# Attention scores of the next batch ahead of the last group of sums, and x ahead of the adjacency tiles

## The edit

On VectorE `attend_lists` is split in two, `attend_scores` and `attend_tops`. Both now run for the next batch inside the aggregation of the present one: the scores in front of the sixth group of sums, the rest behind that group and the key search that follows it. TensorE's product of the quarter maxima (`share_tops`) goes from between two adjacency tiles to the end of the period before. ScalarE's exponentials stand behind one eviction of a transposed adjacency tile in place of three. The messages of the second layer get another buffer (`sq`), so that `prod` is free for the scores. SyncE issues the load of x in front of the four adjacency tiles and the store of y, no longer behind them.

```diff
--- before.py
+++ after.py
@@ -130,7 +130,6 @@
 
         sent_rest = prod[:, 0:2 * T * FW].rearrange("p (k t w) -> p k t w", k=2, t=T)
         sent_rest_upper = upper(sent_rest)
-        messages = prod[:, SN * F:SN * F + T * F].rearrange("p (t f) -> p t f", t=T)
         score = sb("score", [P, AS * HEADS])
         lrelu = sb("lrelu", [P, AS * HEADS])
         row_top = sb("row_top", [P, T * HEADS])
@@ -153,6 +152,7 @@
         work = sb("work", [P, 3, T, F])
         u, uc, sq = work[:, 0], work[:, 1], work[:, 2]
         from_list = sq
+        messages = sq
         stat = sb("stat", [P, 4, T])
 
         last_stat = sb("last_stat", [P, 5, T])
@@ -446,11 +446,11 @@
                     load_adj(next_b, range(4 + EARLY, T))
                 load_residual(b)
                 if after_next:
+                    load_x(after_next)
                     load_adj(after_next, range(4))
                 if b.j:
                     store_y(batches[b.j - 1])
                 if after_next:
-                    load_x(after_next)
                     write_table(after_next)
                     load_adj(after_next, range(4, 4 + EARLY))
 
@@ -651,11 +651,9 @@
                 if t % 2 == 1:
                     last.then_inc(keys_ps_ready, 1)
 
-            def extract(b, tiles, between=None):
+            def extract(b, tiles):
 
                 for t in tiles:
-                    if between and t == tiles[0] + 3:
-                        between()
                     transpose_tile(b, t)
                     if t > tiles[0]:
                         keys_of_tile(b, t - 1)
@@ -835,9 +833,7 @@
 
             def period(b, next_b, after_next):
                 if next_b:
-                    extract(next_b, range(EARLY, T), lambda: share_tops(b))
-                else:
-                    share_tops(b)
+                    extract(next_b, range(EARLY, T))
                 sum_quarters(b)
                 return_states(b)
                 if next_b:
@@ -851,6 +847,8 @@
                 else:
                     for g in range(KG):
                         aggregate(b, g)
+                if next_b:
+                    share_tops(next_b)
 
             batch0, batch1 = batches[:2]
             project(batch0)
@@ -859,6 +857,7 @@
             forward_rows(batch0)
             project(batch1)
             extract(batch1, range(EARLY))
+            share_tops(batch0)
             pipeline(period)
 
 
@@ -968,10 +967,10 @@
 
             def period(b, next_b, after_next):
                 if next_b:
-                    copy_adjT(next_b, range(EARLY, EARLY + 3))
+                    copy_adjT(next_b, (EARLY,))
                 exponentials(b)
                 if next_b:
-                    copy_adjT(next_b, range(EARLY + 3, T))
+                    copy_adjT(next_b, range(EARLY + 1, T))
                 if b.j:
                     last_deviation(batches[b.j - 1])
                 factors(b)
@@ -1228,7 +1227,7 @@
                 s.after(a)
                 score_sums(0, SN)
 
-            def attend_lists(b):
+            def attend_scores(b):
                 s = Steps(dve, attend_step, STEPS_ATTEND * b.j)
                 dve.wait_ge(lists_loaded, 16 * (GROUPS * GS + LS + QS) * (b.j + 1))
                 products(b, SN, SG, G0, L0)
@@ -1261,13 +1260,15 @@
                 s.after(a_long)
                 dve.tensor_tensor(per_head(score, SG, SL), per_head(lrelu, SG, SL),
                                   state[:, GROUPS, TOP:SW].unsqueeze(1).broadcast_to([P, LS, HEADS]), ALU.subtract)
+                return s
+
+            def attend_tops(b, s):
                 dve.wait_ge(tops_ps_ready, b.j + 1)
                 a = s(dve.tensor_reduce(shared_top[:, :], tops_ps.rearrange("p q h -> p h q"), X, ALU.max))
                 s.after(a)
                 dve.tensor_tensor(per_head(score, SL, AS), per_head(lrelu, SL, AS),
                                   shared_top[:, :].unsqueeze(1).broadcast_to([P, QS, HEADS]), ALU.subtract
                                   ).then_inc(exp_in_ready, 1)
-                return s
 
             def list_states(b, s):
                 dve.wait_ge(exp_ready, b.j + 1)
@@ -1535,7 +1536,7 @@
 
             def period(b, next_b, after_next):
 
-                attend = attend_lists(b)
+                attend = attends[b.j]
                 if next_b:
                     take_keys(next_b, (3,))
                 list_states(b, attend)
@@ -1577,9 +1578,13 @@
                 aggregate(b, range(3, 5))
                 if after_next:
                     take_keys(after_next, (1,))
+                if next_b:
+                    attends.append(attend_scores(next_b))
                 aggregate(b, (5,))
                 if after_next:
                     take_keys(after_next, (2,))
+                if next_b:
+                    attend_tops(next_b, attends[next_b.j])
                 finish(b, agg)
                 assert agg.count == STEPS_AGG, agg.count
 
@@ -1594,6 +1599,8 @@
             extract_quarters(batch0, quarters)
             row_scores(batch0)
             take_keys(batch1, (0, 1, 2))
+            attends = [attend_scores(batch0)]
+            attend_tops(batch0, attends[0])
             pipeline(period)
             last_scale(batches[-1])
```

## What the kernel has to compute

```python
feats   = einsum('bnf,hfo->bhno', x, kernel)
f_self  = einsum('bnf,hfd->hbnd', x, attention_kernel)
f_other = einsum('bnf,hfd->hbdn', x, attention_kernel_2)
masked  = adj * einsum('hbnd,hbdm->hbnm', f_self, f_other)
masked  = where(masked >= 0, masked, 0.2 * masked) / sqrt(16)
attn    = softmax(masked + where(adj == 0, -1e9, 0)) * (adj != 0)
x1 = layernorm(x + relu(attn @ feats + bias))
out = layernorm(x1 + (adj / clip(sum(adj, 2), 1)) @ x1)
```

## Where the time went without the edit

| | before |
|---|---|
| time, median of 3 runs | 640.67 us (638.64 to 641.21) |
| profiled execution, time | 640.45 us |
| profiled execution, span | 638.7 us |
| granted TensorE clock, mean | 0.79 |
| busy: TensorE, VectorE | 426.4 us (67%), 423.4 us (66%) |
| busy: GpSimd, ScalarE | 395.9 us (62%), 312.8 us (49%) |
| moved by DMA | 112.16 MB |
| chain that ended last | TensorE 38%, VectorE 31%, DMA 8% |

### Its profile

How to read it: one execution, slowest core, us unless ns; L and a number is a source line. 1 busy time by engine, 2 the same in 40 slices (tenths; PEclk the granted TensorE clock), 3 DMA queues, 4 the chain that set the end, 5 groups by cost and what they waited for, 6 DMA issues and landing times.

```text
span 638.7 us, 13650 instructions
## 1 busy us (share of the span) xinstructions
PE 426.4 (67%) x5170; PEld 401.8 (63%) x5170; DVE 423.4 (66%) x1131; ACT 312.8 (49%) x631; POOL 395.9 (62%) x367
## 2 busy tenths in 40 slices
PE   0685663678964897679767996499658975371190
PEld 0674653668954797569756896489547975271190
DVE  8322631995599468966697569936995589867721
ACT  0264252314585366744673568436753577134315
POOL 8037677767775767857775767577767777570000
PEclk9998786766987598668976798659975997695686
DMA  5399289566968497848965796759693983221101
GB/s 158 112 318 328 85 253 235 135 217 153 263 179 267 101 237 225 264 87 232 274 208 145 187 283 169 223 132 241 201 285 93 222 247 68 68 47 28 27 2 25
DMA packets 75654, 112.16 MB, mean 176 GB/s; under 512 B 45796, under 2 KB 57798, under 8 KB 75558
## 3 DMA queue, kind: packets, MB, share of 16 engines
q1 hardware_dynamic: 64550, 87.85, 42.2%
q0 software_dynamic: 11008, 23.05, 20.1%
HBM read 101.26 MB, written 9.61 MB: 174 GB/s over the span
## 4 chain that ended last, share of the span: by engine, by line
PE 38%; DVE 31%; DMA 8%; issue 7%; ACT 6%; SPq 5%; POOL 3%; POOLq 1%; ACTq 0%; DVEq 0%
PE mid L819 15%; PE mid L617 8%; PE ring L629 5%; PE mid L648 5%; SPq L396 4%; ACT work L923 4%; DVE prod L1215 4%; POOL gathered L525 3%; DMA x_in<-in_x_dram 3%; PE mid L606 3%; DMA adj_in<-in_adj_dram 3%; DVE keys L1080 3%; DMA gathered<-table,quarter_index 3%; DVE prod L1205 2%; DVE score L1211 2%
## 5 line engine op out<-in xcount | busy, mean ns | idle before, releaser
L525 POOL DMA_INDIRECT gathered<-table,index x192 | 222.8, 1160 | 96.1 <-DVE index L1069 49.1
L888 ACT CAST adjT<-ring 128x1536 fp8e4<-128x1536 bf16 x96 | 133.9, 1406 | 87.9 <-PE ring L629 53.5
L819 PE MATMUL mid<-x_parts,adjT 128*128 128x192 bf16 (+3 forms) x1152 | 117.5, 264 | 24.4 <-DVE x_parts L1382 24.4
L819 PEld LDWEIGHTS mid<-x_parts,adjT 128*128 128x128 fp8e4 (+3 forms) x1152 | 108.8, 106 | 26.8 <-DVE x_parts L1382 24.6
L525 POOL DMA_INDIRECT gathered<-table,list_index x96 | 103.2, 1075 | 29.2 <-issue 28.6
L629 PE MATMUL ring<-ident_bf,adj_in 128*128 128x128 bf16 (+3 forms) x1152 | 88.6, 235 | 31.8 <-DMA adj_in<-in_adj_dram 22.4
L629 PEld LDWEIGHTS ring<-ident_bf,adj_in 128*128 128x128 bf16 (+3 forms) x1152 | 79.4, 110 | 38.8 <-DMA adj_in<-in_adj_dram 25.6
L648 PE MATMUL mid<-key_mat,adjT 128*128 128x128 f16 (+1 forms) x1248 | 92.5, 230 | 12.4 <-ACT adjT L888 11.7
L648 PEld LDWEIGHTS mid<-key_mat,adjT 128*128 128x128 fp8e4 (+1 forms) x1248 | 80.9, 104 | 15.8 <-issue 9.2
L1080 DVE MAX8 keys<-mid 128x8 f32<-128x252 f32 x96 | 36.0, 416 | 53.3 <-PE mid L648 53.3
L1390 DVE TENSOR_REDUCE prod<-mid 128x128 f32<-128x384 f32 x48 | 26.7, 556 | 62.9 <-PE mid L819 62.9
(11 more groups left out here) (202 smaller groups left out, 716.0 us busy)
## 6 DMA issues: line engine op xcount, KB each, us to landing
adj_in<-in_adj_dram SPq DMA_DIRECT2D x88, 750.0 KB
table<-proj SPq DMA_DIRECT2D x8, 704.0 KB
adj_in<-in_adj_dram SPq DMA_DIRECT2D x8, 468.8 KB
gathered<-table,index POOLq DMA_INDIRECT x192
x_in<-in_x_dram SPq DMA_DIRECT2D x8, 352.0 KB
gathered<-in_x_dram SPq DMA_DIRECT2D x8, 352.0 KB
out_dram<-work SPq DMA_DIRECT2D x8, 352.0 KB
gathered<-table,list_index POOLq DMA_INDIRECT x96
```

The source lines that it names most:

```text
L525: pool.indirect_dma_start(dst, None, src, bass.IndirectOffsetOnAxis(ap=index, axis=0), bounds_check=last, oob_is_err=False).then_inc(semap ...
L819: last = pe.matmul(mid[0:ROWS[t], g % 2, 256 * (t % 2):256 * (t % 2) + 3 * F], adjT[b.p][0:ROWS[c], c, P * t:P * t + ROWS[t]], x1_upper[0: ...
L888: act.copy(adjT[b.p][:, :, P * t:P * t + ROWS[t]], ring[:, t % 2, :, 0:ROWS[t]], saturate=False).then_inc(adjT_ready, 1)
```

## Forecast, written ahead of the run

The bound was a 68 us period per batch, its path passing through VectorE, then SyncE's x transfer. 3.5 + 3.3 = 6.8 us, discounted to 5.5, gave 33 us over six periods plus 2: 640.7 - 35 = 606 us, between 594 and 626.

## Timing with the edit

Slower: a run takes 2.2% more time than it did.

The changed kernel takes 653.85 us (650.63 to 656.23, 4 runs) against 639.65 us before: ratio 1.0219, 95% interval 1.017 to 1.0267. It is slower by 14.2 us, where 606 us were forecast.

A forecast was written before the change was run, and what follows sets the result against it.

The forecast's parts named there:

- 3.5 us per period from x: TensorE idles 3.5 us per period for the x transfer, landing at 344.61 us; loading x first removes all of it.
- VectorE's wait for the square root: VectorE's 5.1 us wait on ScalarE's root, behind the same x transfer; 1.6 us remain with x loaded first.
- 3.3 us per period from the scores: Of the scores' 4.74 us on VectorE, 3.3 leave the path, hidden in waits behind the fifth group of sums.
- A discount of 1.3 us per period for the quarter gathers: 6.8 us per period cut to 5.5: gathers start as late as 368.4 us, scores near 371 us need them landed.
- The product of the maxima, moved to the end of the period before, gives slack and not path: The product of the quarter maxima no longer stops TensorE between adjacency tiles; counted as slack, with no gain in path.
- The strongest way to a slower kernel: Gathers hold VectorE before its last group; 8.5 us of wait in six periods gives about 651 us; slower had chance 0.05.
- the gain of 6.8 us: Gain per full period before the discount: 3.5 us from x plus 3.3 us from the scores.
- The two gains: Per full period, 3.5 us of TensorE's wait for x and 3.3 us of VectorE's scores, added to 6.8 us.

## Afterwards

### Why the prediction was wrong

The main cause: the scores of the next batch were moved ahead of the time at which their data lands, together with steps on other engines that wait for them. The last of GpSimd's 18 list and quarter gathers is issued at 370.3 us of the trace and lands at 379.8 us; VectorE reaches the moved scores at about 373.5 us and stands for 6.3 us. TensorE's product of the quarter maxima needs the scores and stands, in the changed order, ahead of the transposes of tiles 6 to 11; ScalarE's exponentials need it too and stand ahead of the eviction of tile 7. So the extraction that used to run during the landing begins only when the scores are done. From the start of the scores to the next key search VectorE needed 4.7 us before (314.26 to 319.00) and 11.4 us after (309.85 to 321.20).

The runs divide the loss. With only x first the kernel took 614.6 us, 39.3 us less than with the whole change. With the maxima and exponentials put back to their old places, and the scores moved behind the sixth sum but still ahead of the final additions, it took 624.4 us, although VectorE then still waited 33.0 us in the span for the gathers. With the scores behind the sixth sum and the maxima and exponentials in their new places it took 655.4 us. So the early maxima and exponentials, behind early scores, make 31.0 of the 39.3 us, and the rest of the change, x as first, 8 to 10 us. With the maxima and exponentials put back and the scores left ahead of the sixth sum it took 666.5 us: there ScalarE scales the messages of the sixth sum ahead of tile 6, and the extraction waits for the scores by that way. With four of the five quarter gathers of a batch left out (32 of 328 gathers) the changed kernel took 604.5 us in place of 653.9; that kernel also has less work.

The early maxima and exponentials cost what they do because a loop sets the period: from the scores over exponentials, states, ranks and lists to the quarter load on VectorE, then the gathers on GpSimd, then landing, then the next scores. The chains of waits give its parts, in us, one period of each:

| kernel | scores to quarter load | gathers issued | landing | period | time |
|---|---|---|---|---|---|
| x first alone | 30.0 | 24.9 | 9.6 | 64.5 | 614.6 |
| both moves (the change) | 36.3 | 24.1 | 9.5 | 70.0 | 653.9 |
| scores moved, x as before | 35.8 | 24.0 | 9.3 | 69.1 | 656.4 |
| change, sixth sum ahead of the scores | 36.3 | 24.8 | 9.8 | 70.9 | 655.4 |
| change, maxima and exponentials put back | 38.8 | 24.1 | 9.5 | 72.4 | 666.5 |
| change, with both of the last two edits | 31.9 | 23.6 | 10.5 | 66.1 | 624.4 |

Two of the three parts hardly differ. The times go with the first one, except among the three kernels near 36 us, whose times differ by no more than their runs scatter (650.6 to 659.3 us).

Point by point:

- *3.5 us per period from x, TensorE's wait for the transfer.* Right in size, a little low: with x first alone the kernel took 614.6 us, 24.7 us less than before, which is 4.1 us in each of six periods. The agreement is in part luck, since more went than the wait: TensorE's transposes and projection of x, 10.5 us at a granted clock of 0.50 in the trace of before, took 5.5 us at 1.00 with x first. TensorE was thus freed of 8.5 us, not 3.5, and VectorE's wait for the square root fell from 5.1 to 0.3 us where 1.6 us had been expected to remain. The gain ends where the loop begins to bind, at 64.5 us.
- *3.3 us per period from the scores, hidden in VectorE's idle time behind the fifth group of sums.* This step failed, and not only in size. The idle time was counted, but the operands of the moved work weren't there in it. With the scores, maxima and exponentials moved and x as before the kernel took 656.4 us, 17.1 us more than before; with x first and the maxima and exponentials in their old places the scores still gained nothing (624.4 us against 614.6 with x first alone).
- *A discount of 1.3 us per period for the quarter gathers.* This is the mis-sized term behind it: their issue was seen to start as late as 368.4 us in the trace of before, and their landing was taken to be near it. It is 9.5 us later. From 368.4 us that makes about 378 us, an estimate from the two traces; the old place of the scores, 382.2 us, lay behind it, and the new one, forecast near 371 us, ahead of it.
- *The product of the maxima, moved to the end of the period before, gives slack and not path.* This step failed too, and it cost most: 31.0 us, as said above, together with the early exponentials. At its old place TensorE had transposed three more tiles before it waited; at the end of the period it stops ahead of all six, 62.9 us in the span against 26.1. With the scores done, transposes of tile 6, its eviction, the exponentials, the eviction of tile 7 and the keys follow one another, 7.5 us until VectorE gets the next keys; it has other work for 4.3 us of them and stands for 3.2 us. 1.28 us of the row is ScalarE's load of its table ahead of the exponentials, which before ran while the scores did (316.60 us, scores until 319.00). This row is why the loop's first part grew by 6.3 us: with the sixth sum put ahead of the scores, 1.6 us less of VectorE's work behind them, it stayed at 36.3 us, and only when the maxima and exponentials went back as well did it fall to 31.9 us.
- *The strongest way to a slower kernel, that the gathers hold VectorE ahead of its last group and with it the sums, keys and exponentials, at 651 us.* The wait came, and the time is nearly the one given, but that is luck: it had a chance of 0.05, and the wait is 5.7 us on the mean of seven batches, not 8.5, less than the gain of 6.8 us that it had to exceed. By itself it would have left the sum on the faster side; TensorE's and ScalarE's late start is what the sum lacked. The trace of before held the warning, a gather issued at 368.4 us for scores wanted at 371 us, and it was priced as a discount.

The two gains were added as if each had its own path. Both shorten or fill time in a period whose floor is the loop: once the scores had moved, x first was worth about 2.6 us (656.4 to 653.9), not clear of noise, though alone it gives 24.7.

Whether a better place for the scores exists was not tried; all places tried ahead of the final additions are slower than x first alone.

### What to carry to other kernels

Before work is moved into an engine's idle time, look up when its operands land, not when their transfer was issued; on an engine that works in order, work placed ahead of its data stops everything behind it, on other engines too. Follow what waits for the moved work: a step that needs it, put early in another engine's order, holds that engine's own work back. Look for the loop that runs through several engines and back to the same point of the next period: its length is the floor of the period, and a wait elsewhere is worth removing only down to it. When two parts of a change act on one period, don't add their gains before asking what each does to that loop.

### What the runs showed of the hardware

An indirect gather's row on GpSimd lasts 1.0 us, but the last of a batch's gathers landed 9.5 us after the start of its row in the middle of the run, and 4.4 us after it in the last period, with the same 1.3 us between issues. The difference goes with the load of the DMA engines: 0.94 busy in the first case, when adjacency tiles are loaded, 0.44 in the second. The windows of the changed kernel (us, length, busy times, granted clock, DMA share, GB/s):

```profile
370.30:379.80 9.50, 6.34 (x92) 6.17 (x89) 1.55 (x6) 2.92 (x4) 7.37 (x8) 1.00 0.94 232
580.20:584.60 4.40, 0.00 (x0) 0.00 (x0) 0.04 (x1) 0.00 (x0) 0.94 (x1) 0.64 0.44 34
```

```profile
580.15 4.38 DMA gathered<-table,quarter_index
```

No run took the adjacency loads away alone, so that they cause the difference is likely and not shown. The gather of the quarter rows, which GpSimd issues after an idle time, landed in 3.1 us (median of eight; the longest took 6.4 us).

TensorE's transposes and projection of x ran at either of its two clocks. Before, where TensorE had been idle for 3.5 us until x landed, their stretch (first line) had a granted clock of 0.50, the lower level of 1.2 GHz; with x first alone they began directly behind the matmuls ahead of them, and their stretch (second line, which also counts the end of a matmul ahead) had 1.00, the level of 2.4 GHz. The same 12 transposes and 24 products took 10.5 and 5.5 us (us, length, then busy times of TensorE, its weight loads, VectorE, ScalarE and GpSimd, granted clock, DMA share, GB/s):

```profile
344.66:355.14 10.48, 10.44 (x36) 9.39 (x36) 5.13 (x10) 5.48 (x10) 8.35 (x8) 0.50 0.25 58
```

```profile
326.71:332.23 5.52, 5.52 (x37) 5.07 (x36) 5.09 (x14) 4.45 (x8) 1.87 (x2) 1.00 0.25 66
```

The Trainium skill, page "Perfetto Trace Analysis", section "DMA Instruction — SWDGE (GPSIMD)", says that the recorded end of such an instruction is that of its descriptor generation and not of the data's movement. The trace agrees: 1.0 us for the row, 9.5 us to the landing.

The Trainium skill, page "DMA: Bandwidth & Descriptors", section "Anatomy of one DMA — SWDGE (gpsimd) path", gives one such transfer about 2.0 us plus its bytes at 436 GB/s; for the 64 KB of a gather (128 rows of 512 bytes) that is an estimate of 2.2 us. The measured 4.4 and 9.5 us, in a row of gathers and beside other loads, are two and four times that, and the measurement decides.
